# Three-layer block, one core: time mix with its next chunk prepared half a chunk ahead, and the first router front in another order

### What does this kernel compute?

```python
# time mix, 16 heads of 8, chunks of 32 in the reference
xx = shift(x) - x;  xxx = x + xx * time_maa_x
m = tanh(xxx @ maa_w1)                       # 4 x 32 columns
mw, mk, mv, mr = (m[f] @ maa_w2[f] for f in range(4))
xw, xk, xv, xr = (x + xx * (time_maa_f + mf) for f in "wkvr")
r, k, v = xr @ Wr, xk @ Wk, xv @ Wv
w = mean_head(time_decay + tanh(xw @ decay_w1) @ decay_w2);  d = exp(-exp(w))
# per head, token by token (the reference does it in chunks):
#   y_t = r_t . (state + (time_faaaa * k_t) v_t^T);  state = d_t * state + k_t v_t^T
out = layernorm(y) * ln_g + ln_b;  x = x + out @ Wo
# router
e = argmax(norm(x) @ gate_w)                 # one of 32 experts for each token
x = x + routed_expert[e](norm(x)) + silu(n @ sg) * (n @ su) @ sd
```

### What was edited?

- `mix_in(c + 1)` is issued in step c, behind the first half's spread values and the pick of the chunk before, and writes bank OB; it was issued for c + 2 at the end of step c, just ahead of the next chunk's spread values, and wrote the fourth WIDE bank. It leaves the prologue for chunk 1.
- `diagonal` moves to the first half of its chunk and writes bank YB; `add_diagonal` follows `pick(c, 0)`. `project(c + 1, 0)` goes ahead of `decay_out`, `project(c + 1, 1)` ahead of `pick(c, 0)`, and `project(c + 1, 2)` ahead of `turn_back`. The first spread of a chunk waits for `shifted` and the keys of the chunk before instead of `mix`.
- The filler matmuls of chunks 0 and 1 (three and one), one of the last chunk's and two of four before `front_turn(3)` are gone.
- VectorE's statistics of y move behind the second half's products, and its shift behind two scans; ScalarE and GpSimd follow in order.
- In the first front, the third chunk's output is added and chunk 0 is routed before its statistics; the fourth chunk's statistics go ahead of the third's shift; `first_places` goes ahead of the last output; the second count and `second_places` go ahead of the shared expert's first output and its addition.

```diff
             return columns.rearrange("p (h q j) -> p j q h", q=2, j=4)
+
+        FIRST_PROJECTED = (1, 0, 2)
 
         def a_pe(pe):
             def turn_x(c):
@@ -236,11 +237,10 @@
             def mix_in(c):
                 pe.wait_ge(s["xs"], c + 1)
                 pe.wait_ge(s["mixers"], 2)
-                after(pe, s["shifted"], 2 * c if c < 2 else 0)
-                after(pe, s["kv"], N_A * (c - 1))
+                after(pe, s["decay_exp"], c)
                 x = a_x[c % 2]
-                pe.matmul(MIX_BANK[:, :], w1_now, x[:, 1:CHUNK + 1], start=True, stop=False)
-                pe.matmul(MIX_BANK[:, :], w1_before, x[:, 0:CHUNK], start=False, stop=True).then_inc(s["mix_in"], 1)
+                pe.matmul(OB[:, :], w1_now, x[:, 1:CHUNK + 1], start=True, stop=False)
+                pe.matmul(OB[:, :], w1_before, x[:, 0:CHUNK], start=False, stop=True).then_inc(s["mix_in"], 1)
 
             def mix_out(c):
...
                 pe.wait_ge(s["tw"], 2 * c + 1)
-                pe.wait_ge(s["decay_mean"], 1)
-                after(pe, s["decay_exp"], c)
-                after(pe, s["diag"], c - 1)
+                pe.wait_ge(s["mix"], c + 1)
...
                     pe.wait_ge(s["rkv"], 3 * c + 3)
+                    pe.wait_ge(s["shifted"], 2 * c + 2)
+                    after(pe, s["kv"], N_A * c)
                 elif c + 1 < STEPS:
                     pe.wait_ge(s["tw"], 2 * c + 4)
                     pe.wait_ge(s["shifted"], 2 * c + 4)
                 else:
                     pe.wait_ge(s["kv"], N_A * c + HALF)
                 for j in range(HALF):
-                    if q == 0 and j == HALF - 1:
-                        pe.wait_ge(s["mix"], min(c + 2, STEPS))
                     rows = slice(32 * j, 32 * j + 32)
...
@@ -296,7 +294,7 @@
             def pick(c, q):
                 pe.wait_ge(s["g"], N_A * c + HALF * q + HALF)
                 if q == 0:
-                    after(pe, s["y"], c)
+                    pe.wait_ge(s["diag"], c + 1)
                 for j in range(HALF):
                     i = pe.matmul(YB[32 * j:32 * j + 32, :], a_spread[:, q * P:q * P + 32], a_g[j],
...
                 pe.wait_ge(s["ruk"], c + 1)
-                pe.wait_ge(s["decay_exp"], min(c + 2, STEPS))
-                after(pe, s["added"], c - 1)
-                pe.matmul(OB[:, :], a_heads, a_ruk, start=True, stop=True).then_inc(s["diag_in"], 1)
+                after(pe, s["y"], c)
+                pe.matmul(YB[:, :], a_heads, a_ruk, start=True, stop=True).then_inc(s["diag_in"], 1)
...
             mix_out(0)
             warm(CHUNK // 2, WARM_BETWEEN)
             decay_hidden(0)
-            warm(CHUNK // 4, WARM_BETWEEN)
+            project(0, 1)
             decay_out(0)
             project(0, 0)
-            project(0, 1)
             turn_x(1)
             project(0, 2)
-            mix_in(1)
-            def keep_busy(c, n):
+
+            def keep_busy(c, n, diagonals):
                 after(pe, s["y"], c)
+                after(pe, s["diag"], diagonals)
...
@@ -381,64 +379,56 @@
                     spread_rows(c, 0)
                 if later_:
                     turn_x(c + 2)
-                if c == 0:
-                    keep_busy(c, 1)
                 if back:
-                    add_diagonal(c - 1)
+                    pick(c - 1, 1)
+                if next_:
+                    mix_in(c + 1)
                 if c == STEPS:
                     front_logits(pe, 0, 1)
                 if back:
-                    pick(c - 1, 1)
+                    turn_y(c - 1)
+                if now:
+                    diagonal(c)
                 if next_:
                     mix_out(c + 1)
-                if back:
-                    turn_y(c - 1)
-                if next_ and c < 2:
-                    keep_busy(c, 2 - c)
                 if 2 <= c < STEPS:
                     project_y(c - 2)
                 if c == STEPS:
                     front_done(pe, 0, "best", 1)
                     for n in range(2):
                         shared_half(pe, 0, 0, n)
-                    front_done(pe, 0, "best", 2)
-                    front_turn(pe, 0, 2)
                     pe.wait_ge(s["y"], STEPS)
                     count_tokens(pe, 0, 0)
                 if now:
                     spread_rows(c, 1)
                 if next_:
                     decay_hidden(c + 1)
+                    project(c + 1, 0)
                     decay_out(c + 1)
-                    project(c + 1, 0)
-                else:
-                    if now:
-                        diagonal(c)
-                        keep_busy(c, 5)
+                    project(c + 1, 1)
+                elif now:
+                    keep_busy(c, 5, c + 1)
                 if now:
                     pick(c, 0)
-                if c == STEPS - 1:
-                    keep_busy_last(1)
-                if next_:
-                    project(c + 1, 1)
-                    diagonal(c)
-                if back:
-                    turn_back(c - 1)
-                if next_:
-                    project(c + 1, 2)
-                if later_:
-                    mix_in(c + 2)
+                    add_diagonal(c)
                 if c == STEPS - 1:
                     pe.wait_ge(s["kv"], N_A * c + HALF + 1)
                     front_turn(pe, 0, 0)
                     keep_busy_last(1)
                     pe.wait_ge(loaded_later, LATER_LOADS * 16)
+                    front_logits(pe, 0, 0)
+                if next_:
+                    project(c + 1, 2)
+                if back:
+                    turn_back(c - 1)
+                if c == STEPS - 1:
                     project_y(c - 1)
-                    front_logits(pe, 0, 0)
                     pe.wait_ge(s["state"], N_A * STEPS)
                     front_turn(pe, 0, 1)
                 if c == STEPS:
                     project_y(c - 1)
+                    front_done(pe, 0, "best", 2)
+                    front_turn(pe, 0, 2)
...
-                if c == STEPS:
-                    front_copy(act, 0, 1)
                 if back:
                     copy_y(c - 1)
                 if c == STEPS:
-                    front_norm(act, 0, 2)
+                    front_copy(act, 0, 1)
                 if next_:
+                    mix(c + 1)
                     shift_mixed(c + 1)
-                    hidden(c + 1)
-                    decay_log(c + 1)
-                if c == STEPS - 1:
+                if now:
                     copy_diagonal(c)
                 if c + 3 < STEPS:
                     norm_x(c + 3)
+                if next_:
+                    hidden(c + 1)
+                    projected(c + 1, 0)
+                    decay_log(c + 1)
                 if c == STEPS - 1:
                     front_norm(act, 0, 0)
+                    front_copy(act, 0, 0)
                 if next_:
-                    projected(c + 1, 0)
+                    projected(c + 1, 1)
                 if back:
                     norm_y(c - 1)
+                if next_:
+                    projected(c + 1, 2)
                 if c == STEPS:
                     front_score(act, 0, 0)
-                    front_copy(act, 0, 2)
-                if next_:
-                    projected(c + 1, 1)
-                    copy_diagonal(c)
                 if back:
                     copy_back(c - 1)
                 if c == STEPS:
+                    front_norm(act, 0, 2)
+                    front_copy(act, 0, 2)
                     gate_shared(act, 0, 0, 0)
                     gate_shared(act, 0, 0, 1)
-                if next_:
-                    projected(c + 1, 2)
-                if later_:
-                    mix(c + 2)
                 if c == 1:
                     masks_in()
                 if c == STEPS - 1:
-                    front_copy(act, 0, 0)
                     front_norm(act, 0, 1)
...
                     weigh(c, 2)
+                    weigh(c, 3)
+                    diagonal(c)
+                if later_:
+                    difference(c + 2)
                 if back and now:
                     power(1, c - 1, c)
-                if now:
-                    weigh(c, 3)
                 if c == STEPS - 1:
                     front_power(pool, 0, 1)
                 if now:
-                    weigh(c, HALF)
-                    weigh(c, HALF + 1)
-                    diagonal(c)
-                    for m in range(HALF + 2, N_A):
+                    for m in range(HALF, N_A):
                         weigh(c, m)
-                if later_:
-                    difference(c + 2)
 
         def a_dve(dve):
             chain = Chain(dve, dve_chain)
...
@@ -823,8 +808,6 @@
                     dve.wait_ge(s["added"], c - 1)
                     front_statistics(dve, chain, c - 2)
                 scan(c, 2)
-                if back:
-                    statistics(1, c - 1)
                 scan(c, 3)
                 if c == STEPS - 1:
```

(63 more changed lines are left out.)

### What did one profiled run look like?

The page is one execution under the profiler, slowest core; times in us unless marked ns, Lnnn a source line. Parts: engine busy times, 40 slices in busy tenths (PEclk is TensorE's granted clock), DMA queues, the critical chain, the costliest instruction groups (busy, mean ns, idle before and its releaser), DMA issues.

```text
span 553.5 us, 16703 instructions
## 1 busy us (share of the span) xinstructions
PE 497.8 (90%) x6472; PEld 306.0 (55%) x6472; DVE 422.3 (76%) x979; ACT 290.9 (53%) x624; POOL 250.7 (45%) x294
## 2 busy tenths in 40 slices
PE   6989888887989988999999999999999868989991
PEld 3323232355445544777767777777767656544540
DVE  3386968987757776878898888899878987747762
ACT  3544344254358864656545555546644433448870
POOL 3556777555614454253344443333233434534442
PEclk9999999999999998999999999999999987899997
DMA  6799820000269962100000000000000000169964
GB/s 183 313 426 285 95 26 0 2 0 20 81 195 271 279 203 68 31 3 21 21 21 22 23 21 22 22 21 21 22 21 8 7 2 16 37 191 275 277 215 139
DMA packets 45326, 54.11 MB, mean 98 GB/s; under 512 B 10880, under 2 KB 36416, under 8 KB 44224
## 3 DMA queue, kind: packets, MB, share of 16 engines
q1 hardware_dynamic: 42688, 47.78, 29.7%
q0 software_dynamic: 2560, 5.26, 2.7%
HBM read 43.55 MB, written 9.48 MB: 96 GB/s over the span
## 4 chain that ended last, share of the span: by engine, by line
PE 61%; DVE 23%; issue 6%; DMA 3%; POOL 3%; ACT 3%; SPq 0%; DVEq 0%; POOLq 0%; ACTq 0%
PE psum L1251 9%; PE psum L1732 7%; PE psum L1750 7%; PE psum L1825 5%; PE psum L1804 4%; PE psum L1270 4%; PE psum L1258 3%; DVE arena L761 3%; POOL sorted_x L1469 2%; PE psum L1773 2%; DVE arena L755 2%; PE psum L277 2%; PE psum L278 2%; DVE arena L2034 2%; DVE arena L2029 2%
## 5 line engine op out<-in xcount | busy, mean ns | idle before, releaser
L2204 POOL TENSOR_TENSOR arena<-arena 128x512 f32<-128x512 f32 x32 | 40.9, 1301 | 108.7 <-issue 102.1
L1497 POOL DMA_INDIRECT y_tok<-arena,to x48 | 46.4, 967 | 64.0 <-ACT arena L1320 62.8
L1920 ACT ACTIVATE arena<-psum 128x512 f32<-128x512 f32 x64 | 37.9, 597 | 45.2 <-PE psum L1732 42.0
L1732 PE MATMUL psum<-arena 128*128 128x512 f32 x128 | 59.2, 605 | 0.8 <-ACT arena L1903 0.7
L1251 PE MATMUL psum<-experts,arena 128*32 x96 | 50.2, 605 | 1.0 <-ACT arena L1310 1.0
L1251 PE MATMUL psum<-arena 128*32 128x512 f32 x288 | 50.9, 605 | 0.0
L661 POOL TENSOR_TENSOR arena<-arena 128x512 f32<-128x512 f32 x32 | 37.2, 1179 | 26.2 <-DVE arena L761 17.5
L1750 PE MATMUL psum<-arena 128*128 128x128 f32 x384 | 47.5, 279 | 1.5 <-ACT arena L1925 1.5
L1750 PEld LDWEIGHTS psum<-arena 128*128 128x128 f32 x384 | 45.2, 192 | 2.5 <-ACT arena L1925 2.5
L2141 POOL TENSOR_TENSOR arena<-arena 128x256 f32<-128x256 f32 (+4 forms) x75 | 33.8, 451 | 24.6 <-ACT arena L1939 17.9
L1732 PEld LDWEIGHTS psum<-arena 128*128 128x128 f32 x128 | 23.0, 190 | 35.5 <-issue 34.0
(11 more groups left out here) (240 smaller groups left out, 1204.7 us busy)
## 6 DMA issues: line engine op xcount, KB each, us to landing
arena<-in_experts SPq DMA_DIRECT2D x48, 384.0 KB, 4.2
experts<-in_experts SPq DMA_DIRECT2D x8, 1536.0 KB, 17.3
arena<-sorted_x SPq DMA_DIRECT2D x48, 64.5 KB, 3.6
sorted_x<-zeros SPq DMA_DIRECT2D x2, 1536.0 KB, 13.7
arena<-in_w_qkv SPq DMA_DIRECT2D x16, 192.0 KB, 3.2
arena<-y_tok SPq DMA_DIRECT2D x8, 256.0 KB, 3.1
x_tok<-in_x SPq DMA_DIRECT2D x4, 256.0 KB, 4.5
arena<-in_w_out SPq DMA_DIRECT2D x16, 64.0 KB, 1.9
```

Of the source, the lines that this page charges most:

```text
L1497: pool.indirect_dma_start(out=y_tok, out_offset=bass.IndirectOffsetOnAxis(ap=f_to[:, s:s + 1], axis=0), in_=f_gy[(s + 4) % 8], in_offset=N ...
L1732: pe.matmul(ring("in", n, j)[:, :], b_w[n % 2][:, which * P:which * P + P], x, start=True, stop=True)\
L1920: act.activation((b_q, b_k)[which][:, part * CHUNK:part * CHUNK + CHUNK], src, ACT.Copy, scale=(D_B ** -0.5, 1.0)[which]).then_inc(h["drai ...
L2204: pool.tensor_tensor(b_yn[:, part], b_y[:, part], b_rec[:, part], ALU.mult).then_inc(h["normed"], 1)
```

### How fast was the old version?

| | us |
|---|---|
| three executions, median (lowest to highest) | 557.3 (556.14 to 558.34) |
| the profiled execution, its own time | 555.4 |
| its span | 553.5 |
| stretch 29 to 51 us (chunk 0): PE busy / DVE busy | 19.65 / 16.71 |
| stretch 51 to 74 us (chunk 1): PE busy / DVE busy | 20.24 / 18.06 |
| stretch 74 to 97 us (chunk 2): PE busy / DVE busy | 19.13 / 21.08 |
| over the span: PE / DVE / ACT / POOL busy | 90% / 76% / 53% / 45% |

### What was predicted before the run?

The prediction took TensorE's chain to set the end of each time mix chunk, with VectorE waiting 19.1 us. Gains of 7.2 us there and 1.5 us in the front, 8.7 us off 557.3, gave 548.6 us, range 544.5 to 554.5.

### What happened to the run time?

New time over old: 0.9919, so faster.

The changed kernel takes 552.94 us (551.83 to 554.01, six executions) against 557.54 us before: ratio 0.9919, 95% interval 0.9898 to 0.9939, so 0.8% faster, 4.6 us by the medians. The profiled execution took 551.8 us, its span is 550.0 us.

What follows compares the result with a forecast made beforehand.

Steps and rivals of the forecast that it cites:

- The time mix: Time mix: mixing matmuls off each chunk's end and statistics moved back, 8.2 us gained less 1 us, so 7.2 us.
- new waits: Time mix: new waits for the later mixing columns and spread values should take back 1 us of 8.2 us.
- The prologue: Time mix, ahead of chunk 0: about 2 us expected off.
- chunk 0: Time mix, first chunk: 1.8 us expected off.
- chunk 1: Time mix, second chunk: 2.9 us expected off.
- chunks 2 and 3: Time mix, last two chunks: 1.5 us expected off together, VectorE being nearly full and waiting little there.
- The stated cause: Chunk ends: `mix_in`, about 1.7 us, leaves TensorE's chain; statistics of y move back, so projections start up to 2.2 us earlier.
- the last term: Front: second numbering no longer behind shared output and addition; places about 2 us sooner, counted as 1.5 us gain.
- The way named for a slower end: Missing fillers halve TensorE's clock for most of one chunk: about 563 us; slower by over 0.5% had chance 0.06.

### Why was the prediction right in direction and half off in size?

The change is 4.6 us faster (ratio 0.9919) because the new order of the time mix takes 6.3 us off by the medians (7.3 us by the ratio), and the new first front, its order and its fewer fillers together, gives about 2 us back. With the time mix changed alone the kernel took 550.3 us against 556.6 (ratio 0.9868, 0.9818 to 0.9919, four executions); with the front changed alone 558.4 us against 556.5 us (ratio 1.0044, 1.0024 to 1.0065). The product, 0.9911, is the whole within its interval.

The time mix, forecast at 7.2 us (8.2 less 1 for new waits), was right in its sum: at the first products of the last chunk the changed kernel leads by 6.8 us (89.40 against 96.22 us), at its second ones by 8.2 us (99.02 against 107.25 us). That the sum came out is in part luck, for its terms were off in both directions. The prologue gave 3.2 us for 2, chunk 0 gave 1.95 us for 1.8, chunk 1 gave 1.6 us for 2.9, and chunks 2 and 3 gave 0.1 and 1.4 us where 1.5 stood for both. What made the prologue's 3.2 us was not split by a run. In chunk 2 VectorE waited 1.2 us for the spread values both before and after.

The stated cause was two things: the mixing matmuls (1.7 us) leave the end of a chunk, and the statistics of y go behind the second half's products. Both count. With the statistics alone put back, the last chunk started 4.25 us later (93.65 against 89.40 us): chunk 1 took 2.9 us longer, where a clock fall comes on top, and chunk 2 1.4 us. Both chunks were then 1.3 us longer than in the kernel before. The kernel took 558.8 us (ratio 1.0033), no faster than the kernel before. At the last chunk it still led by 2.6 us, what was left of the 5.2 us won in the prologue and chunk 0, which have no statistics to move. TensorE waited 1.99 us for the second products in that run, 0.74 us in the changed kernel: they open the chain of the three projections and of the next chunk's spread values, so what VectorE does ahead of them lengthens the chunk.

The failed step is the last term: "the places begin about 2 us sooner", counted as a gain of 1.5 us since "part of that TensorE's own shared work will hold back". The sign is wrong. The places did not begin 2 us sooner: the ninth sorting DMA, the first that needs them, was issued at 138.88 us, with the time mix changed alone at 139.02; with the front changed alone it gained 1.1 us. And they were not alone at the limit. The chain before ran through the places, but the shared expert's last matmul ended only 1.7 us before the routed experts began (158.74, 160.46 us). Where that matmul is what they wait for, they begin 0.57 us behind it (155.67, 156.24 us), so the shared work had 1.15 us to spare. With the front changed alone it ended 2.2 us later and the routed experts began 1.0 us later. In the changed kernel the second count stands ahead of the first shared output. TensorE runs its matmuls in the kernel's order, so it waits 1.89 us for the last route, and the shared output, whose inputs were there at 130.5 us, starts at 132.4 us; with the time mix changed alone it starts at 129.4 us, in that very wait, and the count at 132.0 is no later. The shared expert then ends at 155.7 against 152.6 us, and with it the routed experts start at 156.2 against 154.3 us. With only the order of the second count undone the shared expert ended 1.4 us and the routed experts started 0.4 us earlier in the trace, now released by the sorted rows, but the kernel was not faster (ratio 0.9939, intervals overlap): so the count's place is shown as part of the mechanism, not as all of the 2 us. The rest of the front's order was not split further, and the fillers came back together with it in the run with the time mix alone. With the four fillers before the fourth turn alone back, the kernel was not faster (ratio 0.9971).

Not all of the loss is the new order's. With the time mix changed alone the lead is 8.4 us at the last chunk's second products (98.89 against 107.25 us) and 6.2 us at the routed experts (154.29 against 160.46), although the front has its old order; it has 6.8 us at half clock there, against 3.4 us before.

The way named for a slower end, a clock that falls when the fillers are gone, half came true. In the changed kernel's profiled execution the time mix keeps full clock without fillers, but three of the seven traces of the new time mix without fillers in chunk 0 fell to half clock in chunk 0 behind a TensorE wait of 1.71 us, which made chunk 0 1.4 us longer (21.6 against 20.2 us). In the front the half clock lasts about 10 us in two stretches, against 3.4 us in one before. With fillers in chunks 0 and 1 and all through the front the traced execution kept full clock there and took 548.5 us, with routed experts from 153.7 us, 2.5 us before the changed kernel's and 0.6 us before those of the time mix alone. So with the clock held, the new order was no later than the old one with its 6.8 us at half clock; the old order at full clock was not run. And the median of ten was 552.1 us, not clearly lower than the changed kernel's 552.9: six executions took 548.5 to 552.4 us at a mean granted clock of 0.975 to 0.980, four took 553.9 to 554.5 us at 0.965 to 0.973. The slower ones had less clock; where they lost it, and why the fillers did not prevent it, is open, and so is how the 2 us of the front divide between the order and the clock.

The Trainium skill, "TensorE: Matmul & The Clock Gate", section "Part 1: The HAM clock gate", says that TensorE's clock is not boosted but throttled to half by default and released by activity. The rows agree in part: no window is below 0.50, and in the windows shown here each fall stands behind a stretch in which TensorE was often waiting (1.88 of 4 us busy ahead of the changed kernel's longer one).

From the routed experts on, the two kernels have the same program, and still the profiled executions differ by 0.7 us (393.0 and 393.8 us to the end of the span); among the experiments that stretch took from 393.0 to 396.7 us. A profiled execution's total is therefore a poor witness for 2 us here; start times inside the trace and medians are needed together.

### What carries over to other kernels?

Look, before an operation is moved up on one engine, at what the other engines do in the wait it leaves: in an in-order queue the thing that waits longest belongs last, and work that is ready belongs ahead of it. When two chains end close together, shortening the one that ended last is worth at most the gap, and lengthening the other costs all that goes beyond the gap: here it was 1.15 us. Of the work an engine does, move what no other engine waits for behind what opens the next chain; with that move undone the rest of this change gained nothing.

### What did the runs show of the hardware?

The same time mix with the same waits kept full clock in one traced execution and fell to half for about 3.4 us in another: in 28 to 32 us TensorE was busy 2.29 to 2.35 of 4 us in the four traces that kept it, and 2.28, 2.43 and 2.61 of 4 us in the three that fell. Filling every wait (4.00 of 4.00 us busy) went with full clock in both traces that had it. The stretches at half clock in the front and the time mix measured 3.4 us or 6.8 us (worked out from the granted clock of 1 us windows). In the changed kernel the longer one began at 130.4 us, inside a TensorE wait that lasted from 130.1 to 132.0 us. From the issue of the last sorting DMA to the first read of the sorted rows it took 3.0 us in some traces and up to 5.3 us in others, with the same rows to sort; what made the difference is not shown.
